# Pair products of a DLRM tower: one matmul per sample on 32 columns of the array, banks of 16 quads

**Profiler page.** One profiled execution on the slowest core, in us unless ns is written; L12 is line 12 of the kernel. 1 busy time (PEld: TensorE's weight loads), 2 busy tenths in 40 slices (PEclk: granted clock), 3 DMA queues, 4 the chain that ended last, 5 costly groups with the idle time before them and its releaser, 6 DMA issues.

```text
span 431.5 us, 8423 instructions
## 1 busy us (share of the span) xinstructions
PE 372.4 (86%) x2688; PEld 344.1 (80%) x2688; DVE 243.9 (57%) x1011; ACT 209.2 (48%) x609; POOL 297.7 (69%) x344
## 2 busy tenths in 40 slices
PE   0775987997958999998989999998989988999887
PEld 0765987876857998897978988897989888898765
DVE  4996568008592049930979059911996069911360
ACT  2442626345632377443843377434843466435732
POOL 4777777777777777777777777777777777774000
PEclk9996998999897999999999999999999999999989
DMA  7995242122233223232323323322223212121000
GB/s 204 257 261 163 72 100 54 51 66 69 71 70 84 65 55 90 68 88 61 81 67 87 78 55 85 76 84 56 78 65 98 67 50 55 51 56 37 2 0 0
DMA packets 20842, 34.27 MB, mean 79 GB/s; under 512 B 6261, under 2 KB 14333, under 8 KB 20807
## 3 DMA queue, kind: packets, MB, share of 16 engines
q0 software_dynamic: 9728, 19.94, 18.3%
q1 hardware_dynamic: 10882, 13.68, 11.9%
q10 hardware_dynamic: 196, 0.24, 0.3%
HBM read 33.82 MB, written 0.01 MB: 78 GB/s over the span
## 4 chain that ended last, share of the span: by engine, by line
POOL 64%; issue 20%; PE 11%; DMA 2%; ACT 1%; DVE 1%; POOLq 0%
POOL rows L364 62%; PE gram_ps L426 2%; PE lookup_ps L391 2%; DMA index<-in_ids_cols 1%; PE mlp_ps L426 1%; PE mlp_ps L452 1%; POOL carrier L362 1%; ACT work L247 1%; DVE work L644 1%; PE rows_ps L405 1%; PE mlp_ps L458 1%; PE lookup_ps L505 1%; PE mlp_ps L505 1%; POOL index_now L359 1%; PE rows_ps L512 1%
## 5 line engine op out<-in xcount | busy, mean ns | idle before, releaser
L364 POOL DMA_INDIRECT rows<-in_tbl,index_now x304 | 289.2, 951 | 90.1 <-issue 87.9
L621 DVE TENSOR_SCALAR one_hot<-ids_all,row_number 125x256 fp32r<-125x256 int32 x448 | 139.0, 385 | 12.1 <-DMA ids_all<-in_ids_rows 6.6
L391 PE MATMUL lookup_ps<-one_hot,part_hi 125*128 125x256 f32 x448 | 118.7, 302 | 18.0 <-DVE part_lo L601 10.5
L391 PE MATMUL lookup_ps<-one_hot,part_lo 125*128 125x256 f32 x448 | 112.9, 290 | 0.0
L391 PEld LDWEIGHTS lookup_ps<-one_hot,part_hi 125*128 125x128 f32 x448 | 89.4, 200 | 19.2 <-issue 15.9
L391 PEld LDWEIGHTS lookup_ps<-one_hot,part_lo 125*128 125x128 f32 x448 | 89.3, 199 | 0.5
L426 PE MATMUL gram_ps<-features 128*128 128x104 f32 x512 | 65.8, 276 | 8.5 <-DVE work L247 5.4
L247 ACT COPY work<-mlp_ps 32x104 f32<-32x104 f32 x256 | 60.4, 236 | 25.7 <-PE mlp_ps L426 22.2
L426 PEld LDWEIGHTS gram_ps<-features 128*128 128x128 f32 x512 | 60.8, 192 | 13.8 <-DVE work L247 6.2
L405 PE MATMUL rows_ps<-ident,rows 128*128 128x128 f32 x304 | 48.3, 293 | 26.2 <-DMA rows<-in_tbl,index_now 24.4
L652 DVE COPY y_row<-mlp_ps 1x256 f32<-1x256 f32 x7 | 4.3, 608 | 109.3 <-PE mlp_ps L463 109.3
(11 more groups left out here) (50 smaller groups left out, 171.9 us busy)
## 6 DMA issues: line engine op xcount, KB each, us to landing
ids_all<-in_ids_rows SPq DMA_DIRECT2D x49, 128.0 KB, 3.1
rows<-in_tbl,index_now POOLq DMA_INDIRECT x304
rows<-in_tbl SPq DMA_DIRECT2D x4, 448.0 KB
work<-in_tbl SPq DMA_DIRECT2D x3, 448.0 KB
dense_t<-in_dense_cols SPq DMA_DIRECT2D x8, 128.0 KB, 2.3
ids_all<-in_ids_rows SPq DMA_DIRECT2D x1, 768.0 KB, 8.9
w2s<-in_w SPq DMA_DIRECT2D x1, 512.0 KB
w1z<-in_w SPq DMA_DIRECT2D x2, 240.0 KB
```

The source lines that it names most:

```text
L364: nc.gpsimd.indirect_dma_start(rows[:, slot, i, :], None, tables[f], bass.IndirectOffsetOnAxis(ap=index_now[:, slot, i:i + 1], axis=0),).t ...
L391: mm = nc.tensor.matmul(out, table[:, c, :], one_hot[:, g % ONE_HOT_SLOTS, c - part[0], :], start=(c == 0 and table is part_hi[u]), stop=( ...
L621: ins = nc.vector.tensor_scalar(one_hot[:, g % ONE_HOT_SLOTS, c - part[0], :], ids_all[0:ROWS, u, :], row_number[0:ROWS, kind, c:c + 1], N ...
```

**Old kernel.**

| what | before |
|---|---|
| time, median of 3 runs | 432.77 us (430.7 to 433.9) |
| span of the profiled execution | 431.5 us |
| TensorE matmul busy | 372.4 us, 86%, 2688 instructions |
| TensorE weight load busy | 344.1 us, 80%, 2688 instructions |
| VectorE busy | 243.9 us, 57% |
| ScalarE busy | 209.2 us, 48% |
| GpSimd busy | 297.7 us, 69% |
| TensorE matmul busy from 220 to 270 us | 46.75 of 50 us |
| GpSimd busy from 220 to 270 us | 38.27 of 50 us |
| GpSimd busy from 400 us on | 0 |
| DMA rate from 220 to 270 us | 74 GB/s |

**Task.**

```python
e = jnp.stack([tbl_0[ids[:, 0]], tbl_1[ids[:, 1]], ..., tbl_25[ids[:, 25]]], axis=1)   # (2048, 26, 128) fp32
combined = jnp.concatenate([dense[:, None, :], e], axis=1)                             # (2048, 27, 128)
interactions = jnp.einsum('bnd,bmd->bnm', combined, combined)
interactions_flat = interactions[:, TRIU_I, TRIU_J]                                    # 351 pairs, k=1
z = jnp.concatenate([dense, interactions_flat], axis=1)
h = jnp.concatenate([z, dense], axis=1)                                                # (2048, 607)
h = jnp.maximum(h @ W_top1 + b_top1, 0.0)                                              # 512
h = jnp.maximum(h @ W_top2 + b_top2, 0.0)                                              # 256
y = h @ W_top3
```

**Modification.** Each sample's products become a matmul of their own: 32 stationary columns by 26 moving columns, with sample j of a quad written to partitions 32j to 32j + 31. The bank then holds wanted blocks alone, so 16 quads fit in one (416 columns), and it is copied out by one copy of 128 partitions. A tile has two banks; the first is copied by ScalarE, the second by VectorE, and the two MLP banks no longer serve for products. The turns of the second tile's rows, VectorE's one-hots and the turn of the products are placed anew around the two banks.

```diff
--- before.py
+++ after.py
@@ -51,12 +51,13 @@
 NG, NO = len(GATHERED), len(ONE_HOT)
 ORDER = [0] + [1 + f for f in GATHERED] + [1 + f for f in ONE_HOT]
 TGROUPS = -(-NG // 4)
-QBANKS = TILE // QUAD // 4
-GRAM_SIDE = [0, 1, 0, 0]
+BANK_QUADS = 16
+QBANKS = TILE // QUAD // BANK_QUADS
+TURNS_AFTER = [range(0, 2), range(2, TGROUPS)]
 MAXSLICE = 4
-TURN_BESIDE = 10
 ONE_HOT_SLOTS = 7
-ONE_HOT_BESIDE = [2, 3, 4, 6, 7, 8, 9]
+ONE_HOT_BESIDE = [range(0, 2), range(2, 5), range(5, 7), []]
+TURN_BESIDE = 3
 
 
 def pair_start(n):
@@ -89,7 +90,7 @@
 
 EARLY = 4
 
-EARLY_FIRST, EARLY_BESIDE = range(5), {2: [5], 3: [6], 7: [7], 8: range(8, 14)}
+EARLY_FIRST, EARLY_BESIDE = range(5), [[5], [6], [7], range(8, 14)]
 SPLIT_AFTER = {1: [0], 5: [1], 6: [2], 7: [3], 9: [4], 11: [5], 13: [6]}
 ACT_TAILS = 2
 SPLIT_AHEAD = 3
@@ -158,7 +159,6 @@
         lookup_ps = [bank(f"lookup_ps{i}") for i in range(2)]
         gram_ps = [bank(f"gram_ps{i}") for i in range(2)]
         mlp_ps = [bank(f"mlp_ps{i}") for i in range(2)]
-        gram_ring = gram_ps + mlp_ps
 
         last_layer1 = lookup_ps + mlp_ps
         last_pairs = rows_ps + gram_ps[0:1]
@@ -214,7 +214,8 @@
             granules += [(u, part.tolist()) for part in np.array_split(np.arange(n), parts)]
         NGRAN = len(granules)
         used_by = [sum(v <= u for v, _ in granules) for u in range(NO)]
-        assert NGRAN % ONE_HOT_SLOTS == 0 and len(ONE_HOT_BESIDE) == ONE_HOT_SLOTS
+        assert NGRAN % ONE_HOT_SLOTS == 0 and sum(map(len, ONE_HOT_BESIDE)) == ONE_HOT_SLOTS
+        assert sum(map(len, TURNS_AFTER)) == TGROUPS
 
         def load_tail(engine, u):
 
@@ -223,37 +224,28 @@
         def raw_table(u):
             return tables[ONE_HOT[u]].rearrange("(p c) d -> p (c d)", p=ROWS)
 
-        def gram_copies(side, r):
-
-            return sum(GRAM_SIDE[n % 4] == side for n in range(r))
-
         def lookup_columns(odd, u):
 
             at = u // 2 % 2 * GROUP
             return lookup_ps[(odd * NO + u) % 2][:, at:at + GROUP]
 
-        def copy_products(engine, copy, side, group, s, r, first):
-
-            if GRAM_SIDE[r % 4] != side:
-                return
-            engine.wait_ge(gram_done, (group * 2 + s) * QBANKS + (r + 1))
-            if first and s == 0 and gram_copies(side, r) == 0:
+        def copy_products(engine, copy, side, group, s, first):
+
+            engine.wait_ge(gram_done, (group * 2 + s) * QBANKS + (side + 1))
+            if first and s == 0:
                 engine.wait_ge(lo_ready, NO)
-            g = s * (TILE // QUAD) + 4 * r
-            for j in range(QUAD):
-
-                part = slice(j * SLOT, (j + 1) * SLOT)
-                src = gram_ring[r % 4][part, 0:4 * QUAD * (NODES - 1)].rearrange("p (w i m) -> p i m w", w=4, i=QUAD)[:, j, :, :]
-                ev = copy(products[part, :, g:g + 4], src)
-            ev.then_inc(gram_copied[side], 1)
+            g = s * (TILE // QUAD) + BANK_QUADS * side
+            src = gram_ps[side][:, 0:BANK_QUADS * (NODES - 1)].rearrange("p (w m) -> p m w", w=BANK_QUADS)
+            copy(products[:, :, g:g + BANK_QUADS], src).then_inc(gram_copied[side], 1)
 
         def for_tiles(late, turn, multiply, between=lambda: None):
 
 
             for r in range(QBANKS):
                 multiply(0, r)
-                if r < TGROUPS and not late:
-                    turn(1, r)
+                if not late:
+                    for q in TURNS_AFTER[r]:
+                        turn(1, q)
             between()
             if late:
                 for q in range(TGROUPS):
@@ -414,18 +406,13 @@
                     if s == 0:
                         pe.wait_ge(lookup_copied, group * NO + NO)
                         pe.wait_ge(dense_copied, group + 1)
-                if not (first and s == 0 and r < 4):
-
-                    side = GRAM_SIDE[r % 4]
-                    pe.wait_ge(gram_copied[side], tile * gram_copies(side, QBANKS)
-                               + (gram_copies(side, r + 1) - gram_copies(side, 4)))
-                if s == 0 and r == 3 and not first:
-                    pe.wait_ge(y_copied, group)
-                for w in range(4):
-                    c = s * TILE + (4 * r + w) * QUAD
-                    mm = nc.tensor.matmul(gram_ring[r % 4][:, w * QUAD * (NODES - 1):(w + 1) * QUAD * (NODES - 1)],
-                                          features[:, c:c + QUAD, :], features[:, c:c + QUAD, PAD:SLOT - 1],
-                                          start=True, stop=True)
+                if not (first and s == 0):
+                    pe.wait_ge(gram_copied[r], tile)
+                for w in range(BANK_QUADS):
+                    for j in range(QUAD):
+                        c = s * TILE + (BANK_QUADS * r + w) * QUAD + j
+                        mm = nc.tensor.matmul(gram_ps[r][j * SLOT:(j + 1) * SLOT, w * (NODES - 1):(w + 1) * (NODES - 1)],
+                                              features[:, c, :], features[:, c, PAD:SLOT - 1], start=True, stop=True)
                 mm.then_inc(gram_done, 1)
 
             def step(turn, odd, kind, n, first):
@@ -435,6 +422,8 @@
                 if i >= 2:
                     bk, bn = STEPS[i - 2]
                     pe.wait_ge(step_copied[bk], group * per_group[bk] + (bn + 1))
+                elif not first:
+                    pe.wait_ge(*((h2_ready, group * (H2 // P)), (y_copied, group))[i])
                 if kind == "pairs":
                     pe.wait_ge(products_turned, (group * 2 + 1) * (NODES - 1) + TURNED_BY[n])
                     for b in range(BLOCKS):
@@ -488,10 +477,10 @@
 
             group = GROUPS - 1
             for m in range(H1 // P):
-                if last_layer1[m] is gram_ring[2]:
-
-                    for side in range(2):
-                        pe.wait_ge(gram_copied[side], TILES * gram_copies(side, QBANKS))
+                if last_layer1[m] is mlp_ps[0]:
+                    pe.wait_ge(h2_ready, group * (H2 // P))
+                if last_layer1[m] is mlp_ps[1]:
+                    pe.wait_ge(y_copied, group)
                 nc.tensor.matmul(last_layer1[m][:, 0:GROUP], w1d[:, m * P:(m + 1) * P], dense_t[:, 1, :], start=True, stop=False)
             for c in range(ZSLICES):
                 pe.wait_ge(products_turned, (TILES - 1) * (NODES - 1) + TURNED_BY[c])
@@ -579,7 +568,7 @@
                                        dense_t[:, odd, :].rearrange("p (b j g) -> p b j g", j=QUAD, g=BLOCK)
                                        ).then_inc(dense_copied, 1)
                 for_tiles(at_start(turn) or last, lambda s, q: copy_rows(group, s, q),
-                          lambda s, r: copy_products(act, nc.scalar.copy, 0, group, s, r, first))
+                          lambda s, r: copy_products(act, nc.scalar.copy, 0, group, s, first) if r == 0 else None)
 
             over_groups(nc.scalar, body)
             for kind, banks in (("pairs", last_pairs), ("layer1", last_layer1), ("layer2", last_layer2)):
@@ -634,8 +623,7 @@
 
                 tile = group * 2 + s
                 for side in range(2):
-                    n_tile = gram_copies(side, QBANKS)
-                    dve.wait_ge(gram_copied[side], tile * n_tile + n_tile)
+                    dve.wait_ge(gram_copied[side], tile + 1)
                 for n, c in TURN_ORDER:
                     if n + 1 < ZSPLIT[c + 1]:
 
@@ -672,13 +660,15 @@
 
                     beside = s * QBANKS + r
                     if first:
-                        for g in EARLY_BESIDE.get(beside, []):
+                        for g in EARLY_BESIDE[beside]:
                             make_one_hot(1, g, False)
-                    if beside in ONE_HOT_BESIDE and not first and not last:
-                        make_one_hot(group + 1, ONE_HOT_BESIDE.index(beside), False)
+                    elif not last:
+                        for g in ONE_HOT_BESIDE[beside]:
+                            make_one_hot(group + 1, g, False)
                     if beside == TURN_BESIDE:
                         turn_products(group, 0)
-                    copy_products(dve, nc.vector.tensor_copy, 1, group, s, r, first)
+                    if r == 1:
+                        copy_products(dve, nc.vector.tensor_copy, 1, group, s, first)
 
                 for_tiles(at_start(turn) or last, lambda s, q: None, multiply)
```

**Estimate beforehand.** The prediction took GpSimd's gathers to set the pace, with TensorE almost as full, and TensorE alone to set the end from 372 us. Sum: 432.8 + 2 (last products) - 0.6 (whole-bank copy), about 434 us; range 424 to 480.

**After the run.** New time over old: 1.072, so slower.

| what | before | changed |
|---|---|---|
| time, median | 432.2 us (430.7 to 433.9) | 463.7 us (461.3 to 468.8) |
| ratio, 95% interval | | 1.072 (1.065 to 1.079): slower |
| span of the profiled execution | 431.5 us | 459.5 us |
| TensorE matmul busy, instructions | 372.4 us, 2688 | 335.9 us, 5760 |
| ScalarE busy | 209.2 us | 126.3 us |

One of the four runs of the changed kernel (468.8 us) is in the slow state, more than 1.5% above the fastest, and every ratio here is taken from fast runs alone.

What follows compares the result with a forecast made beforehand.

Steps and rivals of the forecast that it cites:

- The gathers set the pace and nothing holds them up: Mid-kernel, GpSimd issues 304 gathers at about 1.25 us each, 380 us in all, held up by nothing; TensorE almost as full.
- A pair of weight load and matmul takes 32 ns: In TensorE's products: 27 ns load plus 5 ns; eight pairs make a quad 0.256 us, 2 us more per 64-quad group.
- its rate of 0.87 ns per column: TensorE weight loads: 128 columns last 192 ns, one column 82 ns, so about 0.87 ns per column.
- The last group's products cost 2 us more at the end: From 372 us TensorE alone sets the end, so the extra 2 us per group count there, +2 us.
- The whole-bank copy saves 0.6 us after the last matmul: After the last matmul, copying out 0.24 x 4 becomes about 0.5, saving about 0.6 us.
- The way to the other side: Four column strips load and multiply at once: 0.13 us per quad, last group gives back 6 us, 426 us; faster 0.23.
- The risk that small matmuls have a floor near 50 ns: Quad 0.4 us, each group 11 us more, TensorE the bound throughout, time past 500 us; slower in general 0.45.
- ScalarE loses some 80 us of copies, off the path: ScalarE does some 80 us less copying, off the path, adding no term to the sum.
- Turning rows in two clumps leaves TensorE about 1 us per group waiting for the copy of rows: Turning rows in two clumps may leave TensorE waiting 1 us per group for the last copy; not in the sum.
- the chances: Whole kernel's time against before: faster 0.23, within 1% 0.32, slower 0.45.

**Why the prediction had the right side for the wrong reason.**

The main cause, outright: the change moved 20 of VectorE's one-hots (the instructions that make the one-hot matrices of the next group) directly behind its copy of the result y out of PSUM. Started there, 0.47 us after the start of a copy that lasts 0.63, the run of one-hots shut GpSimd's gather out until the run ended, in five of six groups. Five gathers of 304 took 5.7 to 8.1 us instead of 0.94, 28.3 us in all, and the last gather started 28.5 us later; the profiled execution is 28.0 us longer, and the medians are 31.5 us apart. With the one-hots moved in the kernel before, and its matmuls and banks kept, it was slower by 6.7% (458.2 us); one wait of VectorE for its own copy of y, in the changed kernel, brought it back to 430.2 us.

Point by point:

- *The gathers set the pace and nothing holds them up.* The first half was right and became the whole result. The second was read from the kernel before and taken to hold for the changed one. This is the step that failed: the prediction never asked what the moved one-hots would do to GpSimd. It looked for risks on the slow side only in TensorE, and put the effect on the gathers at nothing; it was 28 us.
- *A pair of weight load and matmul takes 32 ns, a quad 0.256 us against 0.224, from a load time that goes by the columns.* Wrong in sign. In the changed kernel a bank of 16 quads, 128 pairs, took 1.28 to 1.61 us in the eight fastest cases, at a granted clock of 1.00, so 10 to 13 ns per pair and 0.08 to 0.10 us per quad; the same 16 quads took 3.6 us before (two runs of 1.79). The sum was off on its own terms too: its rate of 0.87 ns per column gives 111 ns for 128 columns, 1 ns under the measured 112 and not 5, and with that a quad of small pairs comes to some 0.23 us, as before. The load of 32 columns alone had been put at 27 ns. Loads last 106 to 113 ns in the trace while pairs follow each other every 9 to 11 ns, so the records of many of them overlap; whether it is the four column strips that let them, no run separates. By the Trainium skill's page TensorEngine Tiling (Array Packing), section Key Properties, different tiles can execute weight loads and matmuls in parallel; the pair times above agree with that.
- *The last group's products cost 2 us more at the end.* They cost 3.0 us less, and little of it arrived: the stretch behind the last gather went from 37.9 to 37.4 us. The products of the last two tiles took 6.7 and 5.1 us, where they took 7.4 each before, although 3.9 and 1.4 us of this were waits for nothing that the profile shows. That these are waits for instructions fits the instruction queue, which moved 0.77 MB instead of 0.26, but was not measured. Some 2 us of the gain went to TensorE's clock (last point below), and 0.8 us more passed between the products of the two tiles. The matmuls alone, in the kernel before, gave 428.0 us against 430.1: that is their worth here.
- *The whole-bank copy saves 0.6 us after the last matmul.* Its own numbers, 0.24 x 4 against about 0.5, give 0.46. From the last product to the first turn of the products VectorE took 0.75 us instead of 1.16, so it saved 0.4.
- *The way to the other side: the four column strips load and multiply at once, a quad takes 0.13 us and the last group gives back 6 us, 426 us.* The rate of the products came out this way, and faster. The time did not: with the waits just told the products gave back 3.0 us, and the kernels with two banks of 16 quads and no held gather took 430.1 to 430.6 us.
- *The risk that small matmuls have a floor near 50 ns and make TensorE the bound.* Not so: with the early one-hots taken away TensorE waited 31.0 us for rows (24.4 before) and the time was 430.1 us.
- *ScalarE loses some 80 us of copies, off the path.* It lost 82.9 us, and no run shows a gain from it.
- *Turning rows in two clumps leaves TensorE about 1 us per group waiting for the copy of rows.* Such waits grew from 2.8 to 6.8 us over the kernel. That is less than 1 us per group, and it cost nothing while the gathers set the pace, since TensorE had time.
- The granted clock, which the prediction left out, fell from 0.97 to 0.86 on average as TensorE idled more. It looks like the cause and is not: the kernel with the one wait had 0.876 in its profiled execution, which took 430.1 us. What it did cost lies on the path at the end. After the last wait for rows there, TensorE's first four turns of rows took 1.12 us instead of 0.66, and the next 16 lookup matmuls 3.41 us instead of 1.89 (changed kernel, then kernel before):

```profile
402.13 3.41 PE lookup_ps L383 x16
372.91 1.89 PE lookup_ps L391 x16
```

In the changed kernel the granted clock was 0.51 from 400.5 to 405.5 us, and TensorE had been busy for 8.8 of the 20.5 us ahead of it; in the kernel before it was 1.00 from 372 to 375 us, with 9.8 of the 12 us ahead busy.

The predicted 434 us was short by 30 us, nearly all of it the gathers' 28 us. The range reached far enough upward, and the chances leaned to slower, only for a TensorE bound that had no part in it: that the outcome fell inside was luck. With the one-hots off the copy of y, the change is worth nothing to half a per cent (ratios 0.9985 and 0.9957).

What hinders the gather fits a port that VectorE and GpSimd share. By the Trainium skill's page SBUF — State Buffer, section "SBUF: two separate sides", such a pair of ports is an exclusive lock between GpSimd and those VectorE instructions that run in a 2-port mode or have two SBUF inputs, and a gather issued by GpSimd cannot have its descriptors written while VectorE holds it in a 2-port mode. The section "A bandwidth-pool intuition that's wrong (but worth ruling out)" has the gather blocked until VectorE's end plus about 115 ns. The traces agree with the end: 0.13 and 0.12 us behind the last one-hot for the gathers at 94.55 and 161.85 us. They differ from the page in how long the lock lasts: the page has it held for one instruction, here it outlasted 20 one-hots, and twice a copy out of PSUM and 8 more. In which mode the one-hots ran, and that a lock is what is at work, was not measured itself.

When a gather was held went with where the first one-hot fell. In 16 groups, of the changed kernel, of the kernel before with the moved one-hots and of the changed kernel with only 8 one-hots there, a gather started between 0.49 us before and 0.39 us after the first one-hot and was held. In the two groups that went free the first one-hot started 0.74 and 0.62 us into a gather and the next gather 0.55 and 0.67 us behind it. Open is why the copy of y, and not a copy of products, sets this up: 28 one-hots that started 0.08 to 0.09 us before the end of a copy of products held nothing, although in four of six groups a gather started in that same range.

**What to carry to other kernels.**

When gathers issued by GpSimd set the pace, a reordering of VectorE's work is a change to the critical path, however idle VectorE is: look at the longest gather, not the mean, and at what VectorE runs beside it. Between a copy and a long back-to-back run of VectorE instructions a wait that costs 0.2 to 0.4 us can be worth 30: here it took the time from 463.7 to 430.2 us. And before a change of several parts is judged, its schedule and its arithmetic are to be timed apart: here the matmuls alone moved the time by -0.6%, the one-hots alone by +6.7%.

**What the runs showed of the hardware that was not expected.**

- Matmuls of 32 stationary and 26 moving fp32 columns, in turn on the four column strips, ran at one pair of load and matmul per 10 to 13 ns at a granted clock of 1.00, against 112 ns for 128 by 104 columns: a quad takes 0.08 to 0.10 us instead of 0.224, although it needs four times the instructions.
- In the products of the changed kernel TensorE had waits of up to 2.7 us, 30.6 us in all, for nothing that the profile shows, and none of these in the products of the kernel before. With the instruction queue at 0.77 MB instead of 0.26 a shortage of instructions is likely, but no run tests it.
- VectorE's run of one-hots gives way to a gather for 0.2 us once per gather (20 in 5.9 to 6.4 us), or not at all (20 in 5.3 us). The second was seen only with a first one-hot that started 0.15 to 0.18 us before the end of the copy of y, in 16 of 18 groups. Behind copies of products, where the overlap was up to 0.09 us, no run began to hold a gather.
